# Relation masks of a graph kernel read from stored rows instead of made on chip, and a reciprocal in place of a logarithm and an exponential

### What is the reference?

```python
h = relu(layernorm(x));  x = x + gcn(h)        # three layers: h @ W, gather by src, segment sum by dst, relu
h = relu(layernorm(x));  x = x + messages(h)

# messages, cut to what the change touches (R = 8 relations, H = 4 heads)
h_src_t = log_map_zero(h)[src]
for r in range(R):
    xr = where((etype == r)[:, None], h_src_t, 0.0)
    msg_t = msg_t + einsum('ei,hio->eho', xr, rel_weight[r])
msg_h = exp_map_zero(msg_t)                    # tanh of the norm
alpha = segment_softmax(score(h, attn_vec, etype), dst)
lam = 2.0 / (1.0 - C * sum(msg_h * msg_h, -1) + EPS)   # 1 - tanh^2 + EPS is the "gap"
w = alpha * lam
mid = project_to_ball(segment_sum(w * msg_h, dst) / (segment_sum(w, dst) + EPS))
h_new = exp_map_zero(mean(log_map_zero(mid), heads))
```

### What does the change do?

The one-hot rows are kept by turn and relation (`onehot[P, NCH, R, C]`). Beside layer 0, in 25 of its turns, TensorE transposes them, ScalarE copies them out and stores them in DRAM (`relrows`). In the message phase SyncE loads the masks of each turn from there, each row spread over 64 partitions by the DMA, in two halves into the one `masks` tile. The source transposes alternate between two pairs of PSUM banks and are issued after column 3 instead of 4. The gap gets its EPS by a ScalarE copy and is inverted by VectorE; the Ln and Exp that inverted it are gone. On ScalarE the squares of `upd` now stand ahead of the squares of the sums, and all `raw_out` ahead of both.

```diff
+        relrows = dram("relrows", (NCH, R, C * P), BF16)
...
+            def load_masks(t, half):
+                if t > 0:
+                    sp.wait_ge(sm["xm"], (t - 1) * C + 4 * half + 4)
+                for a in range(2):
+                    rows_of = relrows[t, a:R:2, 4 * P * half:4 * P * half + 4 * P].rearrange("(k q) e -> k q e", k=1)
+                    sp.dma_start(masks[D * a:D * a + D, :, 4 * P * half:4 * P * half + 4 * P], bc(rows_of, [D, 4, 4 * P])) \
+                        .then_inc(s_mask[half], 16)
...
             for t in range(NCH):
                 if t + 2 < NCH:
                     load_sources(t + 2)
+                    load_masks(t + 2, 0)
+                    load_masks(t + 2, 1)
                 if t >= 2:
                     load_x1(t)
                 store_sums(t)
...
+        def source_bank(t, c):
+            return bank[2 * (t % 2) + c // 4][:, c % 4 * P:(c % 4 + 1) * P]
...
                     raw(pe, t, c)
                     if t + 1 == NCH:
                         continue
-                    if c == 1:
-                        one_hots(pe, t + 1)
-                    if c == 4:
+                    if c == 3:
                         sources(pe, t + 1)
-                    for n in {2: (0, 1), 4: (2, 3), 5: (4, 5), 6: (6,), 7: (7,)}.get(c, ()):
-                        mask(pe, t + 1, n)
...
-                nc.scalar.activation(gap, thA, ACT.Square).then_inc(sm["tanh_sq"], 1)
-                act.wait_ge(sm["tanh_sq"], t + 1)
+                nc.scalar.activation(gap, thA, ACT.Square).then_inc(sm["gap"], 1)
+                act.wait_ge(sm["gap"], 2 * t + 1)
                 nc.scalar.activation(gap, gap, ACT.Copy, bias=1.0, scale=-1.0).then_inc(sm["gap"], 1)
-                act.wait_ge(sm["gap"], t + 1)
-                nc.scalar.activation(gap_ln, gap, ACT.Ln, bias=eps_b[:], scale=1.0).then_inc(sm["gap_ln"], 1)
-                act.wait_ge(sm["gap_ln"], t + 1)
-                nc.scalar.activation(conformal, gap_ln, ACT.Exp, scale=-1.0).then_inc(sm["conformal"], 1)
+                act.wait_ge(sm["gap"], 2 * t + 2)
+                nc.scalar.activation(gap, gap, ACT.Copy, bias=EPS, scale=1.0).then_inc(sm["gap_eps"], 1)
                 act.wait_ge(sm["clip"], t + 1)
                 nc.scalar.activation(ball_ln1, ball, ACT.Ln, bias=1.0, scale=1.0)
                 nc.scalar.activation(ball_ln2, ball, ACT.Ln, bias=1.0, scale=-1.0).then_inc(sm["ln"], 1)
-                if t + 2 < NCH:
-                    for n in range(4):
-                        mask_out(act, t + 2, n)
                 if t + 1 < NCH:
-                    raw_out(act, t + 1, 0)
-                    raw_out(act, t + 1, 1)
...
+                    for m in range(4):
+                        raw_out(act, t + 1, m)
+                if B:
+                    act.wait_ge(sm["upd"], t)
+                    nc.scalar.activation(updsq, upd, ACT.Square).then_inc(sm["updsq"], 1)
                 if A:
                     act.wait_ge(sm["agg"], t + 1)
                     nc.scalar.activation(sqa, aggs[t % 2][:, :, 0:H * D], ACT.Square).then_inc(sm["aggsq"], 1)
...
-                    dve.wait_ge(sm["conformal"], t + 1)
+                    dve.wait_ge(sm["gap_eps"], t + 1)
+                    done.wait(done(V.reciprocal(conformal, gap)))
...
+                def relation_rows_out(n):
+                    u, k = n % 2, min(2, NCH - 2 * n) * R * C
+                    act.wait_ge(s_relpe, n + 1)
+                    if n >= 2:
+                        act.wait_ge(s_relst[u], 16 * (n // 2))
+                    nc.scalar.copy(relst[0:k, u, :], bank[6][:].bitcast(BF16)[0:k, 0:P]).then_inc(s_relact, 1)
+                    act.wait_ge(s_relact, n + 1)
+                    act.dma_start(relrows.rearrange("t r (c e) -> (t r c) e", e=P)[2 * R * C * n:2 * R * C * n + k, :],
+                                  relst[0:k, u, :]).then_inc(s_relst[u], 16)
```

More of the change, by code:

```diff
@@ L50, in sem, with dram @@
             return ctx.enter_context(nc.semaphore(name))
-        def dram(name, shape):
-            return nc.dram_tensor(name, shape, F32).ap()
+        def dram(name, shape, dt=F32):
+            return nc.dram_tensor(name, shape, dt).ap()
         nodes = dram("nodes", (N, NW))
@@ L79, in build @@
         floor_b = sb("floor_b", [P, 1])
-        eps_b = sb("eps_b", [P, 1])
         lnc_b = sb("lnc_b", [P, 1])
@@ L90, in build @@
         dnextf = sb("dnextf", [P, 1])
-        onehot = sb("onehot", [P, SC, R], BF16)
+        onehot = sb("onehot", [P, NCH, R, C], BF16)
+        relst = sb("relst", [P, 2, P], BF16)
         cont = sb("cont", [P, SC])
@@ L136, in build @@
         masks = sb("masks", [P, 4, C * P], BF16)
-        pairsel = sb("pairsel", [R, 4, P], BF16)
         xm = sb("xm", [P, C, 4 * P])
@@ L183, in build @@
         twice = [rows_flat[:, 2 * C * D * (1 - s):2 * C * D * (2 - s)].rearrange("p (c f) -> p c f", f=2 * D) for s in range(2)]
-        ohT = zbuf[0:R, :, :].rearrange("p c f -> p (c f)").bitcast(BF16)
-        ohc = hdb[:].rearrange("p c f -> p (c f)")[:, 0:C * R // 2].bitcast(BF16)
+        relations = onehot[:].rearrange("p t r c -> p (t r c)")
         rawsb = hT[:].rearrange("p a b -> p (a b)").rearrange("p (c f) -> p c f", f=H * D)
@@ L206, in build @@
         first_free += 3 * AC + ACB
-        ball, ball_ln1, ball_ln2, gap, gap_ln, conformal, weight, atanh, factor_b = \
-            (part(first_free + n * CH, CH) for n in range(9))
+        ball, ball_ln1, ball_ln2, gap, conformal, weight, atanh, factor_b = \
+            (part(first_free + n * CH, CH) for n in range(8))
         pair = [psum(f"banks{2 * i}{2 * i + 1}", [P, 2 * 512]) for i in range(4)]
@@ L229, in build @@
         s_nodeact = sem("node_sqrt")
+        s_rel, s_relpe, s_relact = sem("relations_marked"), sem("relations_transposed"), sem("relations_copied")
+        s_relst = [sem(f"relation_rows_stored{u}") for u in range(2)]
+        s_mask = [sem(f"masks_loaded{half}") for half in range(2)]
         s_turn_sp, s_turn_dve = sem("sp_turn"), sem("dve_turn")
@@ L248, in build @@
         sl = {}
-        for name in ("step", "xc1", "sq1", "var1", "std1", "z", "t_ps", "t", "mm", "relu", "back", "u", "xc2", "sq2",
+        for name in ("xc1", "sq1", "var1", "std1", "z", "t_ps", "t", "mm", "relu", "back", "u", "xc2", "sq2",
                      "var2", "std2", "o3", "chain", "carry"):
@@ L270, in build @@
         sm = {}
-        for name in ("step", "ohc", "oh_ps", "oh", "mask_ps", "mask", "sources", "xm", "raw", "rawsb", "ext", "squares", "log",
-                     "norms", "tanh_in", "ball", "tanh", "tanh_sq", "gap", "gap_ln", "conformal", "clip", "ln", "scaled", "agg",
+        for name in ("step", "sources", "xm", "raw", "rawsb", "ext", "squares", "log",
+                     "norms", "tanh_in", "ball", "tanh", "gap", "gap_eps", "clip", "ln", "scaled", "agg",
                      "aggsq", "upd", "updsq", "o", "chain_end", "carry"):
@@ L436, in attention_sp @@
             load(0, 1)
+            for u in range(2):
+                sp.wait_ge(s_relst[u], 16 * ((NCH + 1) // 2 + 1 - u >> 1))
+                sp.wait_ge(s_dx1[u], 16 * every(1, u))
+            for half in range(2):
+                for a in range(2):
+                    rows_of = relrows[0, a:R:2, 4 * P * half:4 * P * half + 4 * P].rearrange("(k q) e -> k q e", k=1)
+                    sp.dma_start(masks[D * a:D * a + D, :, 4 * P * half:4 * P * half + 4 * P], bc(rows_of, [D, 4, 4 * P])) \
+                        .then_inc(s_mask[half], 16)
             with sp.Fori(0, NCH // 2 - 1) as i:
@@ L476, in attention_sp @@
                 load_x1(t)
+            load_masks(1, 0)
+            load_masks(1, 1)
             for t in range(NCH):
@@ L531, in attention_pool @@
                 pool.wait_ge(s_out[s], (NCH // 2 + 1 - s) * 16 * C)
-        MASKS = 8
         bulk_read = {}
[L536 to L552, removed]
+        def source_bank(t, c):
+            return bank[2 * (t % 2) + c // 4][:, c % 4 * P:(c % 4 + 1) * P]
         def sources(pe, t):
             pe.wait_ge(s_src[t % 2], 32 * (t // 2 + 1))
-            if t > 0:
-                pe.wait_ge(sm["xm"], t * C)
+            if t > 1:
+                pe.wait_ge(sm["xm"], (t - 1) * C)
             for c in range(C):
-                ins = nc.tensor.transpose(bank[c // 4][:, c % 4 * P:(c % 4 + 1) * P], twice[t % 2][:, c, :], ident[:])
+                ins = nc.tensor.transpose(source_bank(t, c), twice[t % 2][:, c, :], ident[:])
                 if c % 4 == 3:
                     ins.then_inc(sm["sources"], 1)
[L563 to L567, removed]
         def raw(pe, t, c):
@@ L593, in message_pe @@
                 .then_inc(sm["carry"], 1)
[L595 to L607, removed]
         def raw_out(act, t, m):
@@ L623, in turn @@
                 A, B = t < NCH, 1 <= t <= NCH
-                if t + 2 < NCH:
-                    one_hots_in(act, t + 2)
-                    one_hots_out(act, t + 2)
```

(38 more changed lines are left out.)

### Where does the old version spend its time?

The page is one execution under the profiler, slowest core; times in us unless marked ns, Lnnn a source line. Parts: engine busy times, 40 slices in busy tenths (PEclk is TensorE's granted clock), DMA queues, the critical chain, the costliest instruction groups (busy, mean ns, idle before and its releaser), DMA issues. The chain is left out here.

```text
span 4215.2 us, 38487 instructions
## 1 busy us (share of the span) xinstructions
PE 2610.0 (62%) x9931; PEld 1611.7 (38%) x9931; DVE 3282.5 (78%) x6025; ACT 2009.6 (48%) x3524; POOL 2551.0 (61%) x2373
## 2 busy tenths in 40 slices
PE   8936626555456665344344555548888888788881
PEld 1213313333233333111113444435555555555551
DVE  8999837676489998566666777777888888888885
ACT  0038714343233343112124555527777777777774
POOL 7778877777577775577775777701333344444333
PEclk9979868888799989555555555558888888888986
DMA  2259847777699999455453232212233233322231
GB/s 54 53 184 342 315 131 248 251 256 246 196 317 329 330 324 318 128 150 153 149 155 85 75 80 76 75 28 54 79 79 79 77 79 80 79 74 74 74 79 46
DMA packets 375554, 632.67 MB, mean 150 GB/s; under 512 B 168100, under 2 KB 173826, under 8 KB 369098
## 3 DMA queue, kind: packets, MB, share of 16 engines
q1 hardware_dynamic: 222598, 272.65, 20.5%
q10 hardware_dynamic: 77364, 282.79, 18.3%
q0 software_dynamic: 75408, 75.12, 9.5%
HBM read 271.44 MB, written 361.62 MB: 150 GB/s over the span
## 5 line engine op out<-in xcount | busy, mean ns | idle before, releaser
L517 POOL DMA_INDIRECT out<-outs,idx_out x392 | 517.5, 1320 | 910.4 <-DVE outs L761 804.7
L1176 POOL DMA_INDIRECT rows<-table,row_of_src x784 | 801.3, 1022 | 281.9 <-issue 231.9
L574 PE MATMUL banks<-relw,xm 128*128 128x256 f32 x3136 | 890.9, 440 | 73.9 <-DVE xm L687 73.0
L574 PEld LDWEIGHTS banks<-relw,xm 128*128 128x128 f32 x3136 | 658.6, 218 | 275.0 <-DVE xm L687 107.1
L1176 POOL DMA_INDIRECT rows<-x_in,idx_dst x392 | 450.7, 1150 | 126.1 <-issue 118.8
L1429 DVE SCALAR_TENSOR_TENSOR score<-score,cont,rows 128x64 f32<-128x64 f32 x1170 | 334.7, 286 | 185.9 <-DMA rows<-table,row_of_src 149.2
L1789 PE MATMUL banks<-ident,zbuf 128*128 128x128 f32 x588 | 137.5, 377 | 537.7 <-DVE zbuf L1451 537.6
L1176 POOL DMA_INDIRECT rows<-nodes,srci x392 | 394.9, 1007 | 123.0 <-issue 117.4
L507 POOL DMA_INDIRECT rows<-table,row_of_src x392 | 377.4, 963 | 140.9 <-issue 112.2
L1666 ACT COPY dots<-banks 128x512 f32<-128x512 f32 x147 | 86.0, 585 | 663.0 <-PE banks L1789 663.0
L1789 PEld LDWEIGHTS banks<-ident,zbuf 128*128 128x128 f32 x588 | 90.2, 188 | 605.5 <-DVE zbuf L1451 605.5
(11 more groups left out here) (319 smaller groups left out, 5909.6 us busy)
## 6 DMA issues: line engine op xcount, KB each, us to landing
table<-outs ACTq DMA_DIRECT2D x144, 512.0 KB, 3.6
hidden<-hT ACTq DMA_DIRECT2D x98, 512.0 KB, 5.4
xd<-hidden ACTq DMA_DIRECT2D x98, 512.0 KB, 5.3
layer_sums<-score SPq DMA_DIRECT2D x147, 256.0 KB, 4.1
table<-outs SPq DMA_DIRECT2D x147, 256.0 KB, 4.1
selfr<-table SPq DMA_DIRECT2D x147, 256.0 KB, 2.9
msums<-xd SPq DMA_DIRECT2D x25, 1056.0 KB, 5.2
nodes<-prod ACTq DMA_DIRECT2D x48, 528.0 KB, 4.0
```

What stands on the lines that cost most here:

```text
L517: pool.indirect_dma_start(out=out[:, :], out_offset=bass.IndirectOffsetOnAxis(ap=idx_out[:, k * C + c:k * C + c + 1], axis=0), in_=o1[:, s ...
L574: ins = nc.tensor.matmul(bank[4 + c // 2][:, 256 * (c % 2):256 * (c % 2) + 256], xm[:, c, q * P:(q + 1) * P], relw[:, q, :], start=(q == 0 ...
L1176: pool.indirect_dma_start(out=ring[:, v, c, :], out_offset=None, in_=table_[:, :], in_offset=bass.IndirectOffsetOnAxis(ap=array[:, j:j + 1 ...
```

### How fast was the old version?

| what | value |
|---|---|
| median of 3 runs | 4223.09 us (4214.57 to 4224.63) |
| profiled execution | 4216.98 us, span 4215.2 us |
| VectorE busy | 3282.5 us (78%) |
| TensorE matmul busy | 2610.0 us (62%) |
| ScalarE busy | 2009.6 us (48%) |
| GpSimd busy | 2551.0 us (61%) |

### Faster or slower?

New time over old: 0.9653, so faster.

The changed kernel takes 4071.43 us (median of 4 runs, 4066.96 to 4075.85) against 4218.83 us before (4 runs, 4208.94 to 4224.63): a ratio of 0.9653, 95% interval 0.9628 to 0.9678. The forecast went by 4223.09 us for the kernel before, which with a fourth run became 4218.83 us: 4 us of the distance come from there.

What follows compares the result with a forecast made beforehand. VectorE was taken to bound the message phase; about 2.1 to 2.2 us saved a turn times 49 turns gave 105 us, the other terms cancelling or slack. 4223 less 105 gave near 4117 us, range 4075 to 4165.

Steps and rivals of the forecast that it cites:

- VectorE sets the pace: Message phase: VectorE bounds it, busy 251.47 of 300 us, idling some 4.4 us a turn of about 27 us.
- Both waits vanish: VectorE's waits on ScalarE for inverted gap (1.63 us a turn) and logarithms (0.75 us) go, for a 0.19 us reciprocal.
- The masks priced at nothing: Message phase: mask work leaving ScalarE (eight casts a turn of about 0.58 us) and TensorE counted as slack, no gain.
- The masks gone from the prologue give back as much: Prologue: dropping the masks there regains the few us that the rows transposed beside layer 0 cost.
- Rows made beside layer 0 cost a few us: Layer 0: transposing the one-hot rows beside it costs a few us, balanced by the masks gone from the prologue.
- The mask loads have room: Message phase: mask loads, 1 MB a turn, have over 15 us between release of a half and its next use.
- A slower TensorE clock, which would have made the kernel slower: Message phase: after one long pause per turn, TensorE stays at its lower clock, above 31 us a turn, near 4425 us; slower 0.05.

### Why the prediction had the main cause right and its sum too small

**The main cause.** The kernel became 147 us faster (4218.83 to 4071.43 us) chiefly because VectorE, which sets the pace of the message phase, no longer waits for ScalarE to invert the gap (1 - tanh^2 + EPS) and to load function tables around it. With the gap's part of the change alone the kernel took 4135.38 us, 83 us less than before; with everything but that part it took 4188.22 us, 30 us less than before and 117 us more than the full change. The other 34 us came only with both.

**VectorE sets the pace: right.** It was busy 251 of 300 us in a steady stretch before and 278 of 300 us after, and nearly every us taken from its waits came off the turn: waits fell from 3.97 to 1.31 us a turn, the reciprocal put 0.34 us back, and the turn fell from 27.00 to 24.66 us.

**Both waits vanish: right.** The wait for the inverted gap (1.62 us a turn) and that for the logarithms (0.76 us) are gone, and come back in full when only the Ln and Exp are put back. Two sizes were off and partly cancel. The reciprocal took 0.34 us, not the 0.19 us of another operation of its shape; the kernel before held reciprocals of 128x8 (0.20 us) and 128x392 (2.60 us), and an estimate between these two gives 0.35 us. And a fourth wait of 0.25 us a turn, on squares that now stand ahead of longer work on ScalarE, went as well and was not counted. For the 48 steady turns 103 us were forecast (2.15 us each), and 114 measured.

**The masks priced at nothing: the step that failed.** The prediction found that the mask making had ended no wait of VectorE and called it slack; outside the turns it let a few us lost and won cancel. So all but the gap stood at nothing in its sum. On top of the gap's part the rest of the change was worth 64 us (4135.38 to 4071.43 us; 56 us between the two traces, 42 of them in the 48 steady turns).

In the turns, the reading came from the kernel before, in which the long wait for the gap still gave the mask making time. With the gap changed and the masks still made on the chip, VectorE's wait for the norms (the logarithms and exponentials that follow the reduction of the squares) rose from 1.17 to 1.89 us a turn. ScalarE began each turn with copying out transposed one-hot rows, for which TensorE first had to finish two blocks of products; these took 3.72 us in turns where TensorE was granted its full clock, and up to 6.60 us where the clock had come down behind a pause of 4 us. Put back into the changed kernel as idle work, that step alone cost 47 us (4077.24 to 4124.07 us). The eight casts a turn, by far the larger share of the mask work on ScalarE (4.7 us of it), cost nothing when put back (4076.32 us). So casts were slack, as forecast, but an in-order wait ahead of the critical logarithm was not. The gap alone gave less than forecast and the masks more; since the change makes both, the two errors cancel, and that the sum of the turns came as near as 103 to 114 us is in part luck.

**"The masks gone from the prologue give back as much" as a few us: the term that was mis-sized.** With the masks loaded and the gap as before, the stretch from the end of the score turns to the first weighting shrank by 8.5 us and the first two turns by 6.3 us, near 15 us together; with the full change they shrank by 11.1 and 10.6 us. Most of the former is one wait of VectorE, for the first masked block of the second turn: 11.09 us before, 11.35 us with the gap alone, 3.46 us with the masks alone, 3.41 us after. In the kernel before, TensorE and ScalarE made all masks of that turn first.

**Rows made beside layer 0 cost a few us: right.** From VectorE's first work in layer 0 to the first gather of the next layer took 541.0 us before and 542.2 us after. From the same start to the last reduction of the score turns it was 5.2 us longer; what lengthened the later layers stays open. Ahead of layer 0, 10.8 us were gained that no step of the forecast held. One gather of GpSimd that no longer stalls beside the new layout of the one-hot rows is 6.2 us of that (below).

**Where the missing time lies.** The traces show 141 us gained and the forecast had 105. Of the 36 us, 11 are in the steady turns, some 8 in the first two, 11 ahead of them and 11 ahead of layer 0; 5 go off for the stretch between.

**The mask loads have room: right.** The DMA share rose from 0.30 to 0.48 and 77 to 128 GB/s, and VectorE never waited for a mask in the steady turns.

**A slower TensorE clock, which would have made the kernel slower: it came, but not for the whole turn.** TensorE pauses over 7 us a turn in the changed kernel. Behind such a pause 32 products took 9.37 us at a granted clock of 0.76, and the other products of the turn (31 on record) 6.86 us at 1.00. The mean in the steady turns was 0.85 against 0.86 before, and VectorE did not wait for the products. The lower clock did cost where a step of ScalarE stood behind those products, as above. The two pairs of banks for the source transposes played no part: with one pair, as before, the changed kernel took 4077.24 us, the same within the noise.

### What carries over to other kernels?

Waits of the kernel before show what ends last there, not what will be slack once the turn is shorter: for each engine, look at which instruction stands ahead of the critical one in program order, and what that one waits for. An amount of busy work on an engine that idles can be free (eight casts, 4.7 us a turn, 0 us) while one step of little work that waits on a third engine, placed ahead of the critical operation, cost 47 us. How long such a step waits depends on the clock that the third engine has just then: the same 16 products took from 3.72 to 6.60 us. Where ScalarE switches between functions of different tables inside a dependent chain, a VectorE operation that saves the switch is worth far more than its own time: 0.34 us for 2.4 us of waits, as long as nothing else on ScalarE moves into the time that is won (then 83 us in all, and not 147).

### What did the runs show of the hardware?

A table switch costs the load of 1.28 us and nothing visible beside it: the operations ahead and behind follow within 0.02 us. The Trainium skill, "ScalarE: Activation LUTs", section "What ACT_TABLE_LOAD costs", adds some 1.38 us of draining to each switch; the traces here have the 1283 ns of the load and not the draining. An Exp behind an Ln loads a table too, each way, in every turn.

TensorE's granted clock changes within a message turn. Sixteen products took 3.72 us at 1.00 (kernel before, behind a pause of 1.00 us); 5.41 us at a mean of 0.68 and 6.60 us at 0.55, both behind a pause of 3.97 us (with the gap's part of the change alone). Pairs of 5.41 us, at 0.68, also came behind a pause of 1.73 us in the kernel before.

Eight VectorE comparisons that write bf16 one-hot rows took 7.21 us where the written elements lie eight apart (kernel before) and 3.83 us with runs of eight contiguous elements (after). GpSimd's indirect DMA that ran beside them took 7.14 us in the first case; in the second those beside them took 0.94 or 0.95 us:

```profile
530.77 7.21 DVE L1341 TENSOR_SCALAR onehot<-etf 128x392 bf16<-128x392 f32 x8
...
530.97 7.14 POOL L1176 DMA_INDIRECT rows<-x_in,idx_dst  x1 [0.30 <-issue]
```

```profile
531.36 3.83 DVE L1294 TENSOR_SCALAR onehot<-etf 128x392 bf16<-128x392 f32 x8
...
532.26 0.95 POOL L1130 DMA_INDIRECT rows<-x_in,idx_dst  x1 [0.30 <-issue]
```

Both traces with the old layout have such a long gather (7.14 and 7.72 us), none of the five with the new one has any over 2.01 us. The last gather starts at 582.1 and 583.0 us with the old layout and at 571.0 to 576.7 us with the new. The one stalled gather is 6.2 us of that (7.14 less 0.95); the rest is not traced to a cause, and the five new traces differ by 5.7 us among themselves. The Trainium skill, "SBUF — State Buffer", section "Who interferes with whom", says that a VectorE operation in a two-port mode and GpSimd shut each other out for a whole instruction; a stall beside the strided writes fits that, though it lasted 7.14 us, as long as all eight comparisons and not one. No run here shows which mode either layout uses.
